# Weights laid out by the host as the matmuls read them: a pairwise bilinear kernel

**Profiler page.** One profiled execution on the slowest core, in us unless ns is written; L12 is line 12 of the kernel. 1 busy time (PEld: TensorE's weight loads), 2 busy tenths in 40 slices (PEclk: granted clock), 3 DMA queues, 4 the chain that ended last, 5 costly groups with the idle time before them and its releaser, 6 DMA issues.

```text
span 692.1 us, 9245 instructions
## 1 busy us (share of the span) xinstructions
PE 598.9 (87%) x3704; PEld 317.3 (46%) x3704; DVE 468.6 (68%) x586; ACT 215.1 (31%) x246; POOL 282.9 (41%) x158
## 2 busy tenths in 40 slices
PE   6989999898979988798897979989798898979970
PEld 3545555444445453444544545444454544435440
DVE  2868878576766767577576766758577586766760
ACT  3452333232323222332332323223232233223220
POOL 0001646263543534345353543535345264443530
PEclk9999999999999999999999999999999899999995
DMA  8999999999999999999999999999999999999994
GB/s 316 418 420 377 402 432 404 429 427 435 427 420 430 423 433 419 424 435 417 432 396 431 410 423 434 405 429 395 435 425 404 418 393 438 428 428 432 430 429 183
DMA packets 20753, 285.20 MB, mean 412 GB/s; under 512 B 2304, under 2 KB 2304, under 8 KB 6528
## 3 DMA queue, kind: packets, MB, share of 16 engines
q1 hardware_dynamic: 19152, 282.08, 97.1%
q10 hardware_dynamic: 1584, 2.88, 1.1%
HBM read 24.90 MB, written 260.05 MB: 412 GB/s over the span
## 4 chain that ended last, share of the span: by engine, by line
PE 44%; DMA 40%; ACT 5%; POOL 4%; DVE 2%; issue 1%; SPq 0%; ACTq 0%; DVEq 0%
DMA out_dram<-out_chunk 36%; PE proj L283 34%; PE turned L262 8%; POOL out_chunk L363 4%; DMA out_dram<-w_stage 3%; ACT out_chunk L330 3%; PE turned L246 2%; ACT s_turned L322 2%; DVE out_chunk L393 1%; DMA w_stage<-w_dram 1%; DVE w_stage L393 1%; ACT w_stage L330 1%; SPq L225 0%; ACTq L344 0%; SPq L207 0%
## 5 line engine op out<-in xcount | busy, mean ns | idle before, releaser
L283 PE MATMUL proj<-w_turned,s_turned 64*128 64x320 f32 (+15 forms) x2944 | 524.8, 487 | 63.0 <-DVE out_chunk L393 46.7
L393 DVE TENSOR_TENSOR out_chunk<-proj,v 128x768 f32<-128x768 f32 (+15 forms) x401 | 338.4, 885 | 183.9 <-PE proj L283 125.2
L283 PEld LDWEIGHTS proj<-w_turned,s_turned 64*128 64x128 f32 x2944 | 249.5, 189 | 281.8 <-issue 121.6
L363 POOL TENSOR_TENSOR out_chunk<-out_chunk,v 128x1024 f32<-128x1024 f32 (+5 forms) x120 | 230.1, 1917 | 337.6 <-ACT out_chunk L330 337.6
L330 ACT COPY out_chunk<-proj 128x1024 f32<-128x1024 f32 (+5 forms) x120 | 108.9, 908 | 269.7 <-PE proj L283 165.4
L393 DVE TENSOR_TENSOR w_stage<-proj,v 128x896 f32<-128x896 f32 (+7 forms) x185 | 130.7, 759 | 19.9 <-DMA out_dram<-w_stage 12.3
L322 ACT COPY s_turned<-turned 128x1024 f32<-128x1024 f32 x64 | 64.8, 1013 | 106.7 <-PE turned L262 105.3
L262 PEld LDWEIGHTS turned<-identity,v 128*128 128x128 f32 x512 | 59.1, 148 | 50.6 <-issue 50.6
L262 PE MATMUL turned<-identity,v 128*128 128x128 f32 x512 | 74.9, 293 | 5.1 <-DMA v<-emb_dram 5.0
L363 POOL TENSOR_TENSOR w_stage<-w_stage,v 128x640 f32<-128x640 f32 (+2 forms) x30 | 52.0, 1732 | 47.9 <-ACT w_stage L330 47.9
L330 ACT COPY w_stage<-proj 128x640 f32<-128x640 f32 (+2 forms) x30 | 24.8, 827 | 54.1 <-PE proj L283 54.1
## 6 DMA issues: line engine op xcount, KB each, us to landing
out_dram<-out_chunk SPq DMA_DIRECT2D x16, 2688.0 KB, 17.0
out_dram<-out_chunk SPq DMA_DIRECT2D x16, 2432.0 KB, 19.0
out_dram<-out_chunk SPq DMA_DIRECT2D x16, 2304.0 KB, 22.1
out_dram<-out_chunk SPq DMA_DIRECT2D x9, 2912.0 KB, 22.5
out_dram<-out_chunk SPq DMA_DIRECT2D x8, 3040.0 KB, 22.3
out_dram<-w_stage SPq DMA_DIRECT2D x8, 3040.0 KB, 22.0
out_dram<-w_stage SPq DMA_DIRECT2D x7, 2912.0 KB, 22.5
out_dram<-out_chunk SPq DMA_DIRECT2D x8, 2496.0 KB, 18.3
```

The lines of the kernel that those rows point to most:

```text
L283: last = pe.matmul(proj[:, t % UNITS, half, at * HD:(at + n) * HD], s_turned[rows, window // TURNED, window % TURNED, :], w_turned[rows, p ...
L363: nc.gpsimd.tensor_tensor(product, product, v[b][:, padded(j, n)], ALU.mult).then_inc(relief_ready, 1)
L393: last = nc.vector.tensor_tensor(by_parity(chunk(r, b, t)[:, to:to + n * D]), proj[:, t % UNITS, :, at * HD:(at + n) * HD], by_parity(v[b] ...
```

**Old kernel.**

| | us |
|---|---|
| median of 3 runs | 695.19 (694.06 to 695.72) |
| the profiled execution, its own time | 694.26 |
| its span | 692.1 |
| PE busy | 598.9 (87%) |
| DVE busy | 468.6 (68%) |
| ACT busy | 215.1 (31%) |
| POOL busy | 282.9 (41%) |
| moved by DMA | 285.20 MB, mean 412 GB/s |

**Computes.**

```python
def reference(r_feature_emb, L0_rec_W):      # (2048, 32, 64) and (496, 64, 64), float32
    PAIRS = np.array(list(combinations(range(32), 2)), dtype=np.int32)   # 496 pairs (i, j)
    v_i = feature_emb[:, PAIRS[:, 0], :]
    v_j = feature_emb[:, PAIRS[:, 1], :]
    proj = jnp.einsum('bpd,ped->bpe', v_i, W)
    return proj * v_j                        # (2048, 496, 64), 260 MB
```

**Change tried.** The host hands the weights over in the layout of w_turned, 128 rows of 496 x 32 values. Twenty DMAs of 16 or 32 pairs (2 or 4 KB in each partition) load them straight to w_turned, all on the sync engine's queue, behind the first eight fields of the first tile. The stage, the turns of weights on TensorE, their copies on ScalarE and ScalarE's loads are gone; the ring has four chunk buffers of its own; and the first tile has the same order of steps and the same relief as all others. The core of the diff:

```diff
-W_ROWS = 8
-W_STAGES = 20
+W_PIECES = [16] * 8 + [32] * 11 + [16]
...
-        out_chunk = sb("out_chunk", [P, OUT_RING - 1, OUT_PAIRS * D])
-        w_stage = sb("w_stage", [P, W_STAGES, W_ROWS * D])
-        out_on_stage = w_stage[:].rearrange("p k m -> p (k m)")[:, 0:OUT_PAIRS * D]
+        out_chunk = sb("out_chunk", [P, OUT_RING, OUT_PAIRS * D])
...
         def order(r, b, last):
-            return [(kind, n) for kind, n in (first_order if is_first(r, b) else later_order)
-                    if not (last and kind == "v" and n == NG)]
-
-        def relieved(r, b, t):
-            return t in relief and not is_first(r, b)
+            first = [("v", 0)] if is_first(r, b) else []
+            return first + [(kind, n) for kind, n in later_order if not (last and kind == "v" and n == NG)]
...
         def load_w(eng, k):
-            eng.dma_start(w_stage[:, k % W_STAGES], w_rows[k]).then_inc(w_loaded[k % W_STAGES], 16)
+            columns = slice(w_first[k] * HD, w_first[k + 1] * HD)
+            eng.dma_start(w_turned[:, columns], w[:, columns]).then_inc(w_loaded[k], 16)
...
-            load_w(sp, 0)
-            for k, (a, z) in enumerate([(0, V_FIRST), (V_FIRST, F)]):
-                sp.dma_start(v[0][:, padded(a, z - a)], emb_rows[0][:, cols(a, z - a)]).then_inc(v_first_loaded[k], 16)
-            for k in range(1, W_STAGES):
+            sp.dma_start(v[0][:, padded(0, V_FIRST)], emb_rows[0][:, cols(0, V_FIRST)]).then_inc(v_first_loaded[0], 16)
+            for k in range(W_FIRST):
+                load_w(sp, k)
+            sp.dma_start(v[0][:, padded(V_FIRST, F - V_FIRST)],
+                         emb_rows[0][:, cols(V_FIRST, F - V_FIRST)]).then_inc(v_first_loaded[1], 16)
+            for k in range(W_FIRST, len(W_PIECES)):
                 load_w(sp, k)
...
-            def turn_w(k):
...
-                for m in range(W_ROWS // 2):
-                    for half in range(2):
-                        rows = slice(half * HALF, (half + 1) * HALF)
-                        last = pe.transpose(turned[:, half, m * HALF:(m + 1) * HALF],
-                                            w_stage[rows, k % W_STAGES, cols(2 * m, 2)], identity[rows, rows])
-                last.then_inc(w_bank_turned, 1)
...
-                if is_first(r, b):
-                    pe.wait_ge(w_bank_kept, needs_w[t])
+                if is_first(r, b) and (t == 0 or needs_w[t] > needs_w[t - 1]):
+                    for k in range(needs_w[t - 1] + 1 if t > 0 else 0, needs_w[t] + 1):
+                        pe.wait_ge(w_loaded[k], 16)
...
-            def keep_w(k):
-                act.wait_ge(w_bank_turned, k + 1)
...
-                if k + W_STAGES < NW:
-                    load_w(act, k + W_STAGES)
...
+    by_parity_of_row = np.asarray(L0_rec_W).reshape(pairs, width // 2, 2, depth).transpose(2, 3, 0, 1)
+    w_turned = np.ascontiguousarray(by_parity_of_row.reshape(2 * depth, pairs * width // 2))
+    arrays = {"emb_dram": np.ascontiguousarray(r_feature_emb), "w_dram": w_turned}
```

More of the change, by code:

```diff
@@ L21 @@
 V_FIRST = 8
-FIRST_TURN = 6
 def cut_steps(fields, most):
@@ L46, in bilinear_interaction @@
     B, F, D = emb.shape
-    NP = w.shape[0]
+    NP = F * (F - 1) // 2
     TILES = B // P
@@ L54, in bilinear_interaction @@
     first_pair = [sum(sizes[:t]) for t in range(NS)]
-    W_PAIRS = W_ROWS * P // D
-    NW = NP // W_PAIRS
+    w_first = [sum(W_PIECES[:k]) for k in range(len(W_PIECES) + 1)]
     chunks = [[] for _ in range(CHUNKS)]
@@ L83, in bilinear_interaction @@
             later_order.append(("v", turn_after[t]))
[L85 to L104, removed]
+    needs_w = [next(k for k in range(len(W_PIECES)) if w_first[k + 1] >= first_pair[t] + sizes[t]) for t in range(NS)]
+    assert w_first[-1] == NP and w.shape == (P, NP * HD) and 2 * D == P and TILES % 2 == 0 and TILES >= 6
+    assert NS % UNITS == 0 and 2 * CHUNKS % OUT_RING == 0 and NG == S_RING
     assert all(chunks) and all(set(chunks[c]) - set(relief) for c in range(CHUNKS))
-    assert event_of[("v", NG)] == len(first_events) - 1 == NW + NG
     emb_rows = emb.rearrange("(s p) f d -> s p (f d)", p=P)
     out_rows = out.rearrange("(s p) n e -> s p (n e)", p=P)
-    w_rows = w.rearrange("n e d -> (n e d)").rearrange("(k x m) -> k x m", x=P, m=W_ROWS * D)
     def cols(first, n):
@@ L140, in bilinear_interaction @@
         pad_cleared = sem("pad_cleared")
-        w_loaded = [sem(f"w_loaded{k}") for k in range(W_STAGES)]
+        w_loaded = [sem(f"w_loaded{k}") for k in range(len(W_PIECES))]
         v_first_loaded = [sem(f"v_first_loaded{k}") for k in range(2)]
         v_loaded = [sem(f"v_loaded{b}") for b in range(2)]
-        w_bank_turned = sem("w_bank_turned")
-        w_bank_kept = sem("w_bank_kept")
         group_turned = [sem(f"group_turned{g}") for g in range(NG)]
@@ L166, in order, with slot, chunk @@
         def order(r, b, last):
-            return [(kind, n) for kind, n in (first_order if is_first(r, b) else later_order)
-                    if not (last and kind == "v" and n == NG)]
-        def relieved(r, b, t):
-            return t in relief and not is_first(r, b)
+            first = [("v", 0)] if is_first(r, b) else []
+            return first + [(kind, n) for kind, n in later_order if not (last and kind == "v" and n == NG)]
         def relieved_before(r, b, t):
-            return (2 * r + b - 1) * NR + sum(n < t for n in relief)
-        def slot(r, b, c):
-            if is_first(r, b):
-                return (c + OUT_RING - 2) % (OUT_RING - 1)
+            return (2 * r + b) * NR + sum(n < t for n in relief)
+        def slot(b, c):
             return (CHUNKS * b + c) % OUT_RING
-        def chunk(r, b, t):
-            k = slot(r, b, chunk_of[t])
-            return out_chunk[:, k] if k < OUT_RING - 1 else out_on_stage
+        def chunk(b, t):
+            return out_chunk[:, slot(b, chunk_of[t])]
         def wait_chunk_free(eng, r, b, c):
             pr, pb = before(r, b)
[L190 to L193, removed]
+            if c >= OUT_RING:
                 eng.wait_ge(stored[b][c - OUT_RING], (r + 1) * 16)
-            elif not is_first(pr, pb):
+            elif not is_first(r, b):
                 eng.wait_ge(stored[pb][c + CHUNKS - OUT_RING], (pr + 1) * 16)
[L197 to L200, removed]
         def in_chunk(t):
@@ L216, in tile @@
                         sp.dma_start(v[1 - b][:, padded(0, F)], emb_rows[s + 1]).then_inc(v_loaded[1 - b], 16)
-                    sp.wait_ge(unit_read[max(t for t in ts if not relieved(r, b, t))], s + 1)
-                    if any(relieved(r, b, t) for t in ts):
+                    sp.wait_ge(unit_read[max(t for t in ts if t not in relief)], s + 1)
+                    if any(t in relief for t in ts):
                         sp.wait_ge(relief_ready, relieved_before(r, b, ts[-1] + 1))
                     sp.dma_start(out_rows[s, :, cols(first_pair[ts[0]], chunk_pairs[c])],
-                                 chunk(r, b, ts[0])[:, cols(0, chunk_pairs[c])]).then_inc(stored[b][c], 16)
-            load_w(sp, 0)
-            for k, (a, z) in enumerate([(0, V_FIRST), (V_FIRST, F)]):
-                sp.dma_start(v[0][:, padded(a, z - a)], emb_rows[0][:, cols(a, z - a)]).then_inc(v_first_loaded[k], 16)
-            for k in range(1, W_STAGES):
+                                 chunk(b, ts[0])[:, cols(0, chunk_pairs[c])]).then_inc(stored[b][c], 16)
+            sp.dma_start(v[0][:, padded(0, V_FIRST)], emb_rows[0][:, cols(0, V_FIRST)]).then_inc(v_first_loaded[0], 16)
[4 more added lines that the diff above has]
+            for k in range(W_FIRST, len(W_PIECES)):
                 load_w(sp, k)
@@ L255, in turn_group @@
                         pe.wait_ge(group_kept[g - 1], 1)
[L256 to L259, removed]
                 for k in range(TURNED):
@@ L289, in super_tile @@
                 for kind, n in order(r, b, last):
-                    if kind == "w":
-                        turn_w(n)
-                    elif kind == "v":
+                    if kind == "v":
                         turn_group(*tile_and_group(r, b, n))
@@ L308, in _ @@
         def _(act):
-            def keep_w(k):
-                act.wait_ge(w_bank_turned, k + 1)
-                kept = w_turned[:, k * BANK:(k + 1) * BANK].rearrange("p (h x m) -> p h x m", h=2, m=W_ROWS // 2)
-                nc.scalar.copy(kept, turned[:, :, 0:BANK // 2].rearrange("p h (m x) -> p h x m", x=HALF)).then_inc(w_bank_kept, 1)
-                if k + W_STAGES < NW:
-                    load_w(act, k + W_STAGES)
             def keep_group(r, b, g):
@@ L329, in relieve @@
                 (_, _, n, _), = steps[t]
-                nc.scalar.copy(by_parity(chunk(r, b, t)[:, in_chunk(t):in_chunk(t) + n * D]),
+                nc.scalar.copy(by_parity(chunk(b, t)[:, in_chunk(t):in_chunk(t) + n * D]),
                                proj[:, t % UNITS, :, 0:n * HD]).then_inc(unit_read[t], 1)
@@ L334, in super_tile @@
```

(30 more changed lines are left out.)

**Estimate beforehand.** The prediction took the store stream to bound the kernel; 2.8 us for two holes, 0.8 for longer weight rows and 0.3 for earlier issue sum to 3.9 us, from 695.19 to 691.3 us, between 688.8 and 694.0.

**After the run.** Run time went down by 0.8%.

The changed kernel takes 689.04 us (688.66 to 689.89, 4 runs) against 694.62 us (693.65 to 695.72) for the kernel before on the same chip. The ratio is 0.992, with a 95% interval of 0.9908 to 0.9932: 5.6 us less. The profiled execution has a span of 686.8 us, 5.3 us under the 692.1 us of before.

The account below looks back on a forecast made before the run.

Parts of the forecast that it names:

- the store stream bounds the kernel: Over 280 us of the steady part, DMA share 1.00 at 424 GB/s, TensorE busy 247 us: transfers have no slack.
- 2.8 us for the holes at 50 to 70 us: End of first tile: holes at 52 to 58 and 66 to 71 us, where stores run out, would go, saving 2.8 us.
- The reasons given for the holes: First tile: DVE makes every product, PE turns weights with hand-over to ACT; change adds relief and all four chunks; 2.8 us.
- hidden and counts for nothing more: Turning and copying of weights in the first tile, 15.1 us of PE, was given no saving of its own.
- The sum stopped at 70 us: Losses against 424 GB/s were listed for 0 to 20 us (3.8, 0.8 us) and 50 to 70 us (2.0, 0.8 us).
- 0.8 us for longer rows: Weight loads near 387 GB/s with 2 KB rows; most now have 4 KB rows, estimated to save 0.8 us.
- 0.3 us for an earlier start: At the kernel's start, earlier issue of the first work gives perhaps 0.3 us.
- The rival, slow reads with a 63 KB stride between partitions: Weight loads before all stores at about 280 GB/s, not 387: 8 us more, about 699 us; chance of slower 0.05.

**Why the prediction was right, and where its sum was short.**

The forecast was a gain of 3.9 us, from 695.19 to 691.3 us, in a range of 688.8 to 694.0. The kernel before took 694.62 us beside the changed one at 689.04 us: 5.6 us, near the fast end of the range.

**The main cause.** In the first tile the kernel before turned each of 31 weight blocks on TensorE, and each turn had to wait until ScalarE had copied the block before it out of the same area of PSUM. This loop (0.50 us from the start of a turn to the copy, 0.59 us for the copy, 0.09 us to the next turn, 1.18 us in all) stood in front of the steps and made the output later than the stores needed it. The DMA engines, which set the time of the kernel, ran at 340 GB/s at 50 to 60 us instead of 431. Putting the turns and copies back into the changed kernel, with the weights still loaded straight to their place, cost 4.3 us (689.60 to 693.91 us, VectorE doing every product of the first tile in both); with the turns kept and only the copies and their waits left out, it took 690.53 us. So about 3.4 us are the hand-over to ScalarE and back. The 0.9 us left for TensorE's own work and its place in the order are not clear of noise, and whether the wait alone or ScalarE's time for the copies does it was not tried apart, with a second area for instance.

**That the store stream bounds the kernel: right.** Both kernels move 424 GB/s at 120 to 400 us and 421 at 400 to 650 us, and the bytes won by 120 us, 2.34 MB, are 5.5 us at that rate.

**2.8 us for the holes at 50 to 70 us: right in place and nearly in size.** They gave 1.26 MB, 3.0 us. The prediction said of both that stores ran out. That holds for the first, at 52 to 58 us, in the stretch of 50 to 60 us with a DMA share (mean busy share of the DMA engines) of 0.81. It does not hold for the second, at 66 to 71 us: the share at 60 to 70 us was 0.99, with 391 GB/s where the changed kernel has 426, while a load of embedding rows was on its way.

**The reasons given for the holes: half right.** The prediction named three things together: turns with their hand-over, no relief in the first tile, three chunk buffers. The missing relief (ScalarE and GpSimd taking every fourth product) does not make the holes by itself: without it in the first tile the changed kernel takes 689.60 us, with the stores fed all through. Relief beside the turns was not tried. The ring of three chunk buffers did not make them either, as said below. The prediction also said that the turning and copying itself, 15.1 us of PE, is "hidden and counts for nothing more". For TensorE's work this is nearly so (690.53 us with all 31 turns and no copies). But what set the pace of the tile was the hand-over, which it named and did not price. The chain of waits does not show this, since it gives the time to PE's turns and projections; equal intervals between turns, whatever the width of the matmuls between them, show it in the timeline.

**The end of the loss was put too early; this is the term that was too small.** The sum stopped at 70 us. The stretch of 70 to 120 us gave 0.63 MB, 1.5 us, for which the prediction had nothing. Nearly all of it, 0.59 MB, came at 110 to 120 us, where the kernel before moved 379 GB/s and the changed one 438; at 80 to 110 us they moved 428 and 425. The stores had not run out there, since the DMA share was 0.97; as at 60 to 70 us, a 1 MB load of embedding rows was on its way (issued at 98.3 us, landed at 117.6 us). The kernel before was still catching up until about 105 us: its stores issued at 60 to 100 us landed 9.2 to 15.9 us later, those issued at 100 to 130 us 17.7 to 22.5 us later, and in the changed kernel 16.5 to 22.5 us at 55 to 130 us; PE was busy 39.70 of 40 us at 80 to 120 us, against 35.47. The loss goes with the turns and copies: at 100 to 120 us the changed kernel without relief moved 412 GB/s with them put back, 427 with the turns alone and 433 with neither (before the change 406, after it 430). How it comes about is open. A further 0.11 MB, 0.3 us, came at 30 to 50 us and had no term either.

**0.8 us for longer rows: right in size, but not by itself.** From 10 to 30 us the change won 0.29 MB, 0.7 us, and with all rows at 2 KB the rates fell back to 387 and 415 GB/s. The Trainium skill, DMA: Bandwidth & Descriptors, "Why small descriptors are slow (HBM only)", tells of about 3 cycles of overhead for each packet beside one for each 32 bytes. An estimate from that page, at one row to a packet, is 67 cycles for 2 KB and 131 for 4 KB, 2% between them in the rate; the traces have 387 GB/s with all rows of 2 KB against 407 with most of 4 KB at 10 to 18 us, 5%, so the direction agrees and the measurement decides the size. But the faster loads kept their worth only where the stores did not run short afterwards: with the turns, their copies and the ring of three chunk buffers put back and the fast loads kept, the kernel took 694.47 us against 694.78 us, the same within the interval, and its lead of 0.39 MB at 30 us was 0.03 MB at 120 us.

**0.3 us for an earlier start: not seen.** The first store is issued at 19.64 us after the change and at 19.26 us before; 0 to 10 us gave 0.05 MB, 0.1 us. In both kernels the first steps wait for the first embedding rows and then run one after the other on PE.

**The fourth chunk buffer.** Alone undone it costs about 1.6 us (690.64 us), a size that the intervals leave loose. Beside the turns and copies it costs 0.6 us (693.91 to 694.47 us), which is within the spread, and neither there nor in the kernel before did an engine wait for a store to leave a chunk at 8 to 60 us. So the lack of it was no cause of the holes before, among which the prediction counted it.

**The rival, slow reads with a 63 KB stride between partitions: did not happen.** The loads ran at 407 GB/s where the contiguous blocks of before ran at 392 (10 to 18 us). With equal rows of 2 KB the two layouts differ little, 387 against 392. The 280 GB/s of this rival stood on no row.

**What to carry to other kernels.**

Where transfers set the time, count the bytes moved by each moment in both kernels; here the difference, over the steady rate, was the gain within 0.9 us in seven kernels, and it showed in which stretch the gain arose and where it ended. Read the DMA share beside it: it tells engines without work from engines that work at a lower rate. Look for equal intervals: a loop of two engines over one buffer paces everything placed in its order, though neither engine looks idle and the chain of waits names the work between. A speed-up ahead of a shortage can be lost again in it, as the faster weight loads were here, so do not expect the parts of such a change to add up one by one.

**What the runs showed of the hardware.**

- Weight loads with mostly 4 KB in each partition ran at 407 GB/s and with 2 KB at 387, same layout and same queue (10 to 18 us, stores not yet issued). Both have the DMA share at 1.04 or 1.05: the share does not tell them apart.
- One queue did about as well as two: the 2 KB loads ran at 387 GB/s from one queue and at 392 from two, with other layouts (63 KB from one partition's row to the next, and contiguous blocks).
- A load of 1 MB among stores can lower the rate with the DMA engines busy: 377 and 380 GB/s in the 10 us or so before such loads landed, at a share of 0.99, where the changed kernel moved 430 and 426. It is not shown what decides it.
- Eight small transposes and one ScalarE copy of 128x512 over one area of PSUM made a loop of 1.18 us; turn and projection without the copy came every 0.79 us.
